# First attention of a five-stage audio tower: the output projection one round later, the denominators read by ScalarE

## The chip, the cores and the metric

The kernel runs on one core of a Trainium2 chip. The metric is the device time of one execution in microseconds. The core has five engines that run side by side and meet at semaphores: TensorE (PE, matmuls), VectorE (DVE), ScalarE (ACT), GpSimd (POOL) and SyncE (SP, which issues DMAs). Matmuls write to PSUM; the other tiles lie in SBUF.

## What is computed

The tower takes 128 x 256 vectors of width 256, condenses blocks of 16 into 2048 tokens, and adds to them, one after the other, a first attention, a first mixture of experts, a second attention and a second mixture of experts. Only the first attention is touched by the change. The reference computes it so, for 128 sequences of 16 tokens and 16 heads of width 16:

```python
Q = (x @ Wq.T + bq).reshape(b, s, H, D)
K = (x @ Wk.T + bk).reshape(b, s, H, D)
V = (x @ Wv.T + bv).reshape(b, s, H, D)
Q = _feature_map(Q)          # elu(t) + 1
K = _feature_map(K)
KV = jnp.einsum('bshd,bshe->bhde', K, V)
K_sum = K.sum(axis=1)
Z = 1.0 / (jnp.einsum('bshd,bhd->bsh', Q, K_sum) + 1e-06)
out = jnp.einsum('bshd,bhde,bsh->bshe', Q, KV, Z)
out = out.reshape(b, s, E)
out = out @ Wo.T + bo
...
h = h + _L0_attn_ref(_layernorm(h, axis=-1), ...)
```

## The kernel before

`build` calls the stages one after another, each a block of its own in which every engine has its own program; at a stage's end all engines meet. The first attention is `stage_attention0`. The 2048 tokens are `NT` = 16 tiles of 128, and each tile runs through a chain of steps. The steps of several tiles are interleaved in rounds: in round p an engine works for tiles p+1, p, p-1, p-2 and p-3, in the order in which its function `step(p)` is written, and `has(p, d)` says whether tile p+d exists. `passes` runs the rounds: 0 to 3 written out, 4 to 13 in a hardware loop of two rounds a turn, 14 to 17 written out again. An engine executes its program strictly in order; what is written behind a waiting instruction waits too. `wait(engine, sem, n)` waits only if n is above zero.

The way of a tile a, with the lines of the kernel before:

1. VectorE normalises the tokens to `a_xn` (`centre`, L634), TensorE transposes them into PSUM, `a_ps_x` (`tokens`, L749), ScalarE copies that to `a_xT` (`take_xT`, L711).
2. TensorE makes queries and keys in `a_ps_qk` (`project_qk`, L759) and values in `a_ps_v` (`project_v`, L766).
3. VectorE adds the biases to `a_qk` (L840) and takes the minimum with zero, `a_low` (L844); ScalarE takes the exponential of it in place (`exps`, L715); VectorE makes `a_q` (L848) and `a_k` (L850) from both. GpSimd spreads the queries by heads to `a_qh`, two instructions a tile (`spread`, L698). VectorE takes the values, `a_v` (L857).
4. TensorE makes scores in `a_ps_s` (`scores`, L778). They are masked into `a_sc`, the first quarter of the partitions by VectorE (`nearby`, L865), the other three by ScalarE with two copies each (`far`, L724).
5. TensorE multiplies by the values and by ones (`values`, L793): `a_ps_o` holds the numerators in its first 256 columns and the denominators in the other 256. It is a single buffer.
6. VectorE adds 1e-6 into `a_den` (L874), inverts it into `a_rden` (L875) and multiplies the numerators, `a_yT` (L876); this is `normed`.
7. TensorE projects `a_yT` into `a_ps_w` (`combine`, L802), and VectorE adds that and the bias `a_bo` to the tokens `h` and takes the statistics of the next norm (`residual`, L881, L883, L609).

TensorE's order in a round is `project_qk(p)`, `scores(p-1)`, `values(p-2)`, `project_v(p)`, `tokens(p+1)`, `combine(p-2)`. VectorE's is `centre(p+1)`, `features_in(p)`, `residual(p-3)`, `features_out(p)`, `nearby(p-1)`, `normed(p-2)`, `take_v(p)`. ScalarE's is `exps(p)`, `far(p-1)`, `take_xT(p+1)`.

Of the kernel before, what the change touches and what calls it, by code (L numbers as in the profile page):

```python
# [638 lines left out]
def stage_attention0(K, weights):  # L639
# [10 lines left out]
    with ExitStack() as ctx:  # L650
# [4 lines left out]
        near = sb("a_near", [P, W])  # L655
        head = sb("a_head", [P, HC])
        ones = sb("a_ones", [P, 2, W])
        xn = sb("a_xn", [P, 2, D])
        xT = sb("a_xT", [P, 2, D])
        qk = sb("a_qk", [P, 2, 4, P])  # L660
# [12 lines left out]
        loaded, masks, blank_set, near_set = weights.loaded, K.sem("a_masks"), K.sem("a_blank_set"), K.sem("a_near_set")  # L673
        norm = norm_sems(K, "a")
        names = ("xn_ready xT_ps xT_ready qk_ps v_ps qk_ready low_in low_ready q_ready k_ready qh_ready v_ready "
                 "s_ps s_near s_far o_ps y_ready w_ps h_ready moved steps").split()
        S = {n: K.sem("a_" + n) for n in names}
        block = ctx.enter_context(nc.Block())

        @block.gpsimd  # L680
        def _(pool):
            batch_mask(pool, same, NPOS, masks, causal=False)
            head_mask(pool, head, HC, D0, masks, 3)
            pool.memset(v[:, :, :, :], 0.0)
            pool.memset(ones[:, :, :], 0.0).then_inc(blank_set, 1)
            pool.wait_ge(blank_set, 1)
            for s in range(2):
                pool.memset(ones[:, s, s * D0:(s + 1) * D0], 1.0)
            for b in range(2):
                last = pool.memset(sc[:, b, :, :], 0.0)  # L690
            last.then_inc(blank_set, 1)

            def spread(a):

                pool.wait_ge(S["q_ready"], a.t + 1)
                wait(pool, S["s_ps"], a.t - 1)
                for c in range(DC):
                    last = pool.tensor_tensor(out=qh[:, a.b, c * HC:(c + 1) * HC, :],  # L698
                                              in0=q[:, a.b, c:c + 1, :].broadcast_to([P, HC, P]),
                                              in1=head[:, :].rearrange("p (h a) -> p h a", a=1).broadcast_to([P, HC, P]), op=ALU.mult)  # L700
                last.then_inc(S["qh_ready"], 1)
            over(pool, 0, NT, spread)

        @block.scalar
        def _(act):
            root_norm(K, act, norm)

            def take_xT(a):
                act.wait_ge(S["xT_ps"], a.t + 1)
                wait(act, S["v_ps"], a.t - 1)  # L710
                act.activation(xT[:, a.b, :], ps_x[:, 0:D], ACT.Copy).then_inc(S["xT_ready"], 1)  # L711

            def exps(a):
                act.wait_ge(S["low_in"], a.t + 1)
                act.activation(low[:, a.b, :, :], low[:, a.b, :, :], ACT.Exp).then_inc(S["low_ready"], 1)  # L715

            def far(a):

                act.wait_ge(S["s_ps"], a.t + 1)
                wait(act, S["o_ps"], a.t - 1)  # L720
                for g in range(1, Q):
                    rows = slice(g * W, (g + 1) * W)
                    for s in range(2):
                        last = act.activation(sc[rows, a.b, :, g * W + s * NPOS:g * W + (s + 1) * NPOS],  # L724
                                              ps_s[a.b][rows, :].rearrange("p (h m) -> p h m", h=H0)[:, :, s * NPOS:(s + 1) * NPOS],
                                              ACT.Copy, scale=near[rows, s * NPOS:s * NPOS + 1])
                last.then_inc(S["s_far"], 1)

            def step(p):
                if has(p, 0):  # L730
                    exps(p)
                if has(p, -1):
                    far(p.at(-1))
                if has(p, 1):
                    take_xT(p.at(1))
            act.wait_ge(near_set, 1)
            act.wait_ge(blank_set, 2)
            take_xT(tile(0))
            passes(act, step)

        @block.tensor
        def _(pe):
# [9 lines left out]
            def project_qk(a):  # L752

                pe.wait_ge(S["xT_ready"], a.t + 1)
                wait(pe, S["qk_ready"], a.t)
                for j, wt in enumerate((wq, wk)):
                    for m in range(DC):
                        for c in range(DC):
                            last = pe.matmul(ps_qk[:, (j * DC + m) * P:(j * DC + m + 1) * P], wt[:, c, m * P:(m + 1) * P],  # L759
                                             xT[:, a.b, c * P:(c + 1) * P], start=(c == 0), stop=(c == DC - 1))  # L760
                last.then_inc(S["qk_ps"], 1)
# [43 lines left out]
            def step(p):  # L805
                if has(p, 0):
                    project_qk(p)
                if has(p, -1):
                    scores(p.at(-1))
                if has(p, -2):  # L810
                    values(p.at(-2))
                if has(p, 0):
                    project_v(p)
                if has(p, 1):
                    tokens(p.at(1))
                if has(p, -2):
                    combine(p.at(-2))
            tokens(tile(0))
            passes(pe, step)

        @block.vector
        def _(dve):
# [45 lines left out]

            def normed(a):

                chain.start(a.t * 2)
                dve.wait_ge(S["o_ps"], a.t + 1)
                wait(dve, S["w_ps"], a.t - 1)
                chain.done(dve.tensor_scalar(out=den[:, a.b, :], in0=ps_o[:, D:2 * D], scalar1=1e-6, scalar2=None, op0=ALU.add))  # L874
                chain.done(dve.reciprocal(rden[:, a.b, :], den[:, a.b, :]))  # L875
                dve.tensor_tensor(out=yT[:, a.b, :], in0=ps_o[:, 0:D], in1=rden[:, a.b, :], op=ALU.mult).then_inc(S["y_ready"], 1)  # L876

# [8 lines left out]
            def step(p):  # L886
                if has(p, 1):
                    centre(p.at(1))
                if has(p, 0):
                    features_in(p)  # L890
                if has(p, -3):
                    residual(p.at(-3))
                if has(p, 0):
                    features_out(p)
                if has(p, -1):
                    nearby(p.at(-1))
                if has(p, -2):
                    normed(p.at(-2))
                if has(p, 0):
                    take_v(p)  # L900
# [21 lines left out]
def head_mask(pool, m, heads, width, sem, n):  # L922

    pool.memset(m[:, :], 1.0).then_inc(sem, 1)
    pool.wait_ge(sem, n + 1)
    pool.affine_select(out=m[:, :], in_=m[:, :], compare_op=ALU.is_ge, fill=0.0, base=0,
                       pattern=[[-width, heads]], channel_multiplier=1).then_inc(sem, 1)
    pool.wait_ge(sem, n + 2)
    pool.affine_select(out=m[:, :], in_=m[:, :], compare_op=ALU.is_ge, fill=0.0, base=width - 1,
                       pattern=[[width, heads]], channel_multiplier=-1).then_inc(sem, 1)  # L930
# [1587 lines left out]
```

## Time and profile before

| | |
|---|---|
| time, median of 3 runs | 1680.97 us (1679.31 to 1681.28) |
| the profiled execution | 1681.01 us, of which the span of the instructions is 1679.3 us |
| first attention, first to last instruction on its tokens | about 340 to 520 us of the span |
| VectorE's `a_qk` of round 3 to that of round 15 | 373.50 to 496.02 us |
| granted share of TensorE's clock over the whole span | 0.933 |

The profile is of one execution. A busy TensorE is not TensorE at its peak, since matmuls are pipelined. PEclk is the share of 2.4 GHz that the chip granted to TensorE, so 0.50 is its low level, 1.2 GHz, and a value between is a mixture of the two. In the timeline the duration of an instruction reaches over the start of the next one on its engine by about 0.1 us, so that a chain is added up from start to start. What stands in brackets is the idle time of the engine ahead of the instruction and what ended it.

### The profile page before, as it was taken

The numbers are of one execution on the slowest core, as the hardware profiler recorded it, in microseconds if no ns is written. First come the engines' busy times: TensorE is split into PE (matmuls) and PEld (weight loads), VectorE is DVE, ScalarE is ACT, GpSimd is POOL, SyncE is SP. The second block draws the span as 40 slices with busy tenths as digits, with TensorE's granted clock in tenths as the row PEclk, the third lists the DMA queues.
The fourth block names the chain that finished last, engine by engine and source line by source line (L and its number), as shares of the span: only waits on it lengthen the run. The fifth ranks groups of instructions, "written<-read, shape, count | busy, mean of one in ns | idle before, by whom it ended". The sixth has DMA issues, their size and how long they took to land. (4 is left out here: it accounts for less than half of the span.)

```text
span 1679.3 us, 29291 instructions
## 1 busy us (share of the span) xinstructions
PE 1404.3 (84%) x9863; PEld 1091.5 (65%) x9863; DVE 1124.6 (67%) x2316; ACT 782.3 (47%) x1431; POOL 766.3 (46%) x429
## 2 busy tenths in 40 slices
PE   3998898957776876766888888888768999999997
PEld 2887787846665543443666766676756677777775
DVE  7999992756664478976787777778536364444445
ACT  3566665533332155652343434343253366666661
POOL 0000000243331069973535455454242779999980
PEclk9999999979996998887999999999859999999999
DMA  4334330000000222516000000000011355665534
GB/s 203 109 142 150 129 134 0 1 1 1 0 0 18 86 81 89 167 59 118 1 1 1 0 0 0 0 0 1 1 52 60 132 209 193 220 222 199 196 137 163
DMA packets 53477, 137.61 MB, mean 82 GB/s; under 512 B 13569, under 2 KB 38497, under 8 KB 47265
## 3 DMA queue, kind: packets, MB, share of 16 engines
q1 hardware_dynamic: 49664, 126.45, 21.9%
q0 software_dynamic: 3744, 10.29, 1.7%
q8 instruction: 38, 0.62, 0.2%
q14 instruction: 31, 0.25, 0.0%
HBM read 118.15 MB, written 18.58 MB: 81 GB/s over the span
## 5 line engine op out<-in xcount | busy, mean ns | idle before, releaser
L1652 POOL TENSOR_TENSOR b_fold<-b_feat 128x1024 f32<-128x1024 f32 x32 | 75.2, 2349 | 218.1 <-ACT b_feat L1692 218.1
L2156 PE MATMUL g_u<-g_xg,w_b 128*128 128x256 bf16 x1518 | 171.5, 274 | 1.7 <-POOL w_b L1246 1.2
L2168 PE MATMUL g_d<-w_b,g_hb 128*128 128x256 bf16 x1116 | 162.5, 275 | 0.0
L2156 PEld LDWEIGHTS g_u<-g_xg,w_b 128*128 128x128 bf16 x1518 | 147.3, 98 | 22.3 <-POOL w_b L1246 1.3
L447 PE MATMUL ps_mean<-x,diag 128*128 128x256 f32 x512 | 118.3, 390 | 46.1 <-ACT diag L406 46.1
L2332 DVE TENSOR_TENSOR g_hf<-g_silu,g_u 128x256 f32<-128x256 f32 x186 | 75.8, 420 | 119.4 <-ACT g_silu L2273 119.0
L1766 PE MATMUL b_ps_f<-wb,b_xb 128*128 128x512 bf16 x576 | 139.5, 389 | 14.2 <-POOL b_xb L1664 11.9
L447 PEld LDWEIGHTS ps_mean<-x,diag 128*128 128x128 f32 x512 | 98.8, 195 | 64.8 <-ACT diag L406 45.9
L1706 ACT ACTIVATE b_fT<-b_ps_t 128x512 f32<-128x512 f32 x128 | 69.3, 592 | 145.9 <-PE b_ps_t L1777 145.9
L1408 POOL TENSOR_TENSOR h<-h,e_rnd 128x512 f32<-128x512 f32 x64 | 133.2, 2117 | 8.5 <-ACT e_rnd L1464 8.5
L2168 PEld LDWEIGHTS g_d<-w_b,g_hb 128*128 128x128 bf16 x1116 | 94.5, 97 | 64.4 <-issue 39.1
L1246 POOL TENSOR_TENSOR w_b<-w_f,w_b 128x2816 bf16<-128x2816 f32 x24 | 132.7, 5528 | 5.3 <-issue 2.7
L1658 POOL TENSOR_TENSOR b_feat<-b_feat,b_frec 128x2048 f32<-128x2048 f32 x32 | 129.6, 4053 | 0.0
L497 POOL TENSOR_TENSOR shift<-shift,pos 128x256 f32<-128x256 f32 x1 | 0.7, 725 | 275.3 <-SPq L473 275.3
L455 PE MATMUL ps_var<-x,diag 128*128 128x256 f32 x512 | 113.2, 379 | 1.7 <-ACT x L411 1.7
L2273 ACT ACTIVATE g_silu<-g_u 128x256 f32<-128x256 f32 x186 | 67.5, 376 | 98.4 <-PE g_u L2156 85.6
L455 PEld LDWEIGHTS ps_var<-x,diag 128*128 128x128 f32 x512 | 97.2, 190 | 15.3 <-ACT x L411 2.1
L698 POOL TENSOR_TENSOR a_qh<-a_q,a_head 128x1024 f32<-128x1024 f32 x32 | 61.4, 1938 | 95.3 <-DVE a_q L848 95.3
L1766 PEld LDWEIGHTS b_ps_f<-wb,b_xb 128*128 128x128 bf16 x576 | 57.3, 100 | 72.8 <-POOL b_xb L1664 12.6
L1692 ACT ACTIVATE b_feat<-b_feat 128x2048 f32<-128x2048 f32 x32 | 61.2, 1911 | 87.4 <-DVE b_feat L1886 87.4
L354 DVE CUSTOM_DVE_ANT_0 prod<-x,wproj 128x256 f32<-128x256 f32 x256 | 89.7, 420 | 10.1 <-DMA x<-in_x 9.9
L2336 DVE TENSOR_TENSOR g_hb<-g_hf,g_hb 128x1280 bf16<-128x1280 f32 x31 | 49.8, 1606 | 69.4 <-ACT g_hb L2281 69.4
(262 smaller groups left out, 3254.4 us busy)
## 6 DMA issues: line engine op xcount, KB each, us to landing
w_f<-in_f_up SPq DMA_DIRECT2D x24, 1408.0 KB
x<-in_x SPq DMA_DIRECT2D x16, 2048.0 KB, 7.6
w_f<-in_f_down SPq DMA_DIRECT2D x24, 640.0 KB
e_grow<-gates SPq DMA_DIRECT2D x8, 1024.0 KB, 4.7
g_xr<-slots SPq DMA_DIRECT2D x23, 260.0 KB, 7.5
slots<-zero SPq DMA_DIRECT2D x1, 5888.0 KB, 22.6
w_f<-expert_outputs SPq DMA_DIRECT2D x8, 512.0 KB, 6.9
e_wu_f<-in_f_up SPq DMA_DIRECT2D x8, 352.0 KB, 5.3
```

What stands on the lines that cost most here:

```text
L354: last = dve.tensor_tensor_reduce(out=prod[:, k, :], in0=x[:, a.k, k * D:(k + 1) * D], in1=wproj[:, :], scale=1.0, scalar=0.0, op0=ALU.mul ...
L447: last = pe.matmul(ps_mean[a.b][:, 0:D], diag[:, a.k, k * P:(k + 1) * P], x[:, a.k, k * D:(k + 1) * D], start=(k == 0), stop=(k == BLK - 1))
L455: last = pe.matmul(ps_var[a.b][:, 0:D], diag[:, a.k, k * P:(k + 1) * P], x[:, a.k, k * D:(k + 1) * D], start=(k == 0), stop=(k == BLK - 1))
L1246: pool.tensor_tensor(out=b[:, slot, 1, 0:up], in0=f[:, s, 0:up], in1=b[:, slot, 0, 0:up], op=ALU.subtract).then_inc(self.low_up, 1)
L1408: pool.tensor_tensor(out=hs, in0=hs, in1=rnd[:, (n.k * NO + j) % 4, :], op=ALU.add).then_inc(S["added"], 1)
L1652: pool.tensor_tensor(out=fold[:, j, :, :], in0=f[:, :, 0:half], in1=f[:, :, half:F1], op=ALU.add).then_inc(S["folded"], 1)
L1658: pool.tensor_tensor(out=f, in0=f, in1=frec[:, s, :].rearrange("p (h a) -> p h a", a=1).broadcast_to([P, 2 * H1, F1]), op=ALU.mult).then_i ...
L1706: act.activation(fT[:, g % 2, j, :, :], ps_t[b][:, :].rearrange("p (h m) -> p h m", h=HG), ACT.Copy).then_inc(S["t_read"], 1)
L1766: last = pe.matmul(out[:, cols], xb[:, a.b, xh, c * P:(c + 1) * P], wb[:, wh, j, c, cols], start=(i == 0), stop=(i == len(parts) - 1))
L2156: last = pe.matmul(ps_u[bank][:, half * SB:(half + 1) * SB], wb[:, slot, wh, w0:w0 + P], x(xh, kc), start=(i == 0), stop=(i == len(parts) ...
L2168: last = pe.matmul(ps_d[n.b][:, a * D:(a + 1) * D], hb[0:w, n.b, hh, c, a * P:(a + 1) * P], wb[0:w, slot, wh, w0:w0 + D], start=(i == 0), ...
L2332: dve.tensor_tensor(out=hf[0:w, n.b, c, :], in0=silu[0:w, c % 2, :], in1=other, op=ALU.mult).then_inc(S["hf_ready"], 1)
```

## The change

Three things are changed, all in `stage_attention0`.

- TensorE: `combine` works for tile p-3 instead of p-2 and stands directly behind `project_qk(p)`; the last tile's follows the rounds.
- VectorE: `residual(p-3)` is written behind `nearby(p-1)`, just ahead of `normed(p-2)`, instead of between `features_in(p)` and `features_out(p)`. The addition of 1e-6 goes from it to ScalarE.
- ScalarE: `denominators(p-2)` reads the denominators from PSUM with 1e-6 as a per-partition bias (`a_eps`, a tile that GpSimd fills once). It is placed between the fourth and the fifth of the six copies of `far(p-1)`. The program has no further load of a function table for it.

```diff
@@ stage_attention0 @@
+        eps = sb("a_eps", [P, 1])
...
+            pool.memset(eps[:, :], 1e-6)
             pool.memset(v[:, :, :, :], 0.0)
@@ scalar @@
-            def far(a):
+            def far(a, quarters):
...
-                for g in range(1, Q):
+                for g in quarters:
...
-                last.then_inc(S["s_far"], 1)
+                if quarters[-1] == Q - 1:
+                    last.then_inc(S["s_far"], 1)
+
+            def denominators(a):
+                act.wait_ge(S["o_ps"], a.t + 1)
+                wait(act, S["y_ready"], a.t - 1)
+                act.activation(den[:, a.b, :], ps_o[:, D:2 * D], ACT.Identity, bias=eps[:, 0:1]).then_inc(S["den_ready"], 1)
 
             def step(p):
                 if has(p, 0):
                     exps(p)
                 if has(p, -1):
-                    far(p.at(-1))
+                    far(p.at(-1), (1, 2))
+                if has(p, -2):
+                    denominators(p.at(-2))
+                if has(p, -1):
+                    far(p.at(-1), (3,))
                 if has(p, 1):
                     take_xT(p.at(1))
@@ tensor @@
                 if has(p, 0):
                     project_qk(p)
+                if has(p, -3):
+                    combine(p.at(-3))
                 if has(p, -1):
                     scores(p.at(-1))
...
                     tokens(p.at(1))
-                if has(p, -2):
-                    combine(p.at(-2))
             tokens(tile(0))
             passes(pe, step)
+            combine(tile(NT - 1))
@@ vector @@
-                chain.start(a.t * 2)
-                dve.wait_ge(S["o_ps"], a.t + 1)
+                chain.start(a.t)
+                dve.wait_ge(S["den_ready"], a.t + 1)
                 wait(dve, S["w_ps"], a.t - 1)
-                chain.done(dve.tensor_scalar(out=den[:, a.b, :], in0=ps_o[:, D:2 * D], scalar1=1e-6, scalar2=None, op0=ALU.add))
                 chain.done(dve.reciprocal(rden[:, a.b, :], den[:, a.b, :]))
...
                     features_in(p)
-                if has(p, -3):
-                    residual(p.at(-3))
                 if has(p, 0):
                     features_out(p)
                 if has(p, -1):
                     nearby(p.at(-1))
+                if has(p, -3):
+                    residual(p.at(-3))
                 if has(p, -2):
                     normed(p.at(-2))
```

The programs of the engines show the same. First TensorE in round 3, the first with an output projection behind it in both kernels; `a_ps_qk` holds queries and keys, `a_ps_s` scores, `a_ps_o` numerators and denominators, `a_ps_v` values, `a_ps_x` transposed tokens and `a_ps_w` the output projection. Before:

```order
L759 MATMUL a_ps_qk<-a_xT,a_wq 128x128 x4
L759 MATMUL a_ps_qk<-a_xT,a_wk 128x128 x4
L778 MATMUL a_ps_s<-a_qh,a_k 32x256 x8
L793 MATMUL a_ps_o<-a_sc,a_v 32x128 x8
L793 MATMUL a_ps_o<-a_sc,a_ones 32x128 x8
L793 MATMUL a_ps_o<-a_sc,a_v 32x128 x8
L793 MATMUL a_ps_o<-a_sc,a_ones 32x128 x8
L766 MATMUL a_ps_v<-a_wv,a_xT 128x256 x2
L749 MATMUL a_ps_x<-ident,a_xn 128x128 x2
L802 MATMUL a_ps_w<-a_wo,a_yT 128x256 x2
```

And the same round now:

```order
L771 MATMUL a_ps_qk<-a_xT,a_wq 128x128 x4
L771 MATMUL a_ps_qk<-a_xT,a_wk 128x128 x4
L814 MATMUL a_ps_w<-a_wo,a_yT 128x256 x2
L790 MATMUL a_ps_s<-a_qh,a_k 32x256 x8
L805 MATMUL a_ps_o<-a_sc,a_v 32x128 x8
L805 MATMUL a_ps_o<-a_sc,a_ones 32x128 x8
L805 MATMUL a_ps_o<-a_sc,a_v 32x128 x8
L805 MATMUL a_ps_o<-a_sc,a_ones 32x128 x8
L778 MATMUL a_ps_v<-a_wv,a_xT 128x256 x2
L761 MATMUL a_ps_x<-ident,a_xn 128x128 x2
```

The two matmuls into `a_ps_w` moved from the end of the round to the place behind the query and key projections, and belong to one tile earlier there.

VectorE in round 3, before:

```order
L840 TENSOR_TENSOR a_qk<-a_ps_qk,a_bqk 128x512
L844 TENSOR_SCALAR a_low<-a_qk 128x512
L881 TENSOR_TENSOR h<-a_ps_w,h 128x256
L883 TENSOR_TENSOR h<-h,a_bo 128x256
L609 BN_STATS moments<-h 128x6
L848 SCALAR_TENSOR_TENSOR a_q<-a_qk,a_low 128x256
L850 SCALAR_TENSOR_TENSOR a_k<-a_qk,a_low 128x256
L865 TENSOR_TENSOR a_sc<-a_ps_s,a_near 32x16x32
L874 TENSOR_SCALAR a_den<-a_ps_o 128x256
L875 RECIPROCAL a_rden<-a_den 128x256
L876 TENSOR_TENSOR a_yT<-a_ps_o,a_rden 128x256
L857 TENSOR_TENSOR a_v<-a_ps_v,a_bv 128x8x2x16
```

And now:

```order
L853 TENSOR_TENSOR a_qk<-a_ps_qk,a_bqk 128x512
L857 TENSOR_SCALAR a_low<-a_qk 128x512
L861 SCALAR_TENSOR_TENSOR a_q<-a_qk,a_low 128x256
L863 SCALAR_TENSOR_TENSOR a_k<-a_qk,a_low 128x256
L878 TENSOR_TENSOR a_sc<-a_ps_s,a_near 32x16x32
L893 TENSOR_TENSOR h<-a_ps_w,h 128x256
L895 TENSOR_TENSOR h<-h,a_bo 128x256
L609 BN_STATS moments<-h 128x6
L887 RECIPROCAL a_rden<-a_den 128x256
L888 TENSOR_TENSOR a_yT<-a_ps_o,a_rden 128x256
L870 TENSOR_TENSOR a_v<-a_ps_v,a_bv 128x8x2x16
```

The residual's three instructions moved from ahead of `a_q` to behind the near scores, and `a_den` is gone from this engine.

## Rows read from the trace of the kernel before

**Rows 1.** The page, whole kernel: busy us, share of the span, instructions.

```profile
PE 1404.3 (84%) x9863; PEld 1091.5 (65%) x9863; DVE 1124.6 (67%) x2316; ACT 782.3 (47%) x1431; POOL 766.3 (46%) x429
```

**Rows 2.** Waits of 357 to 519 us: who for whom, total us, times, longest.

```profile
PE a_ps_w L802 <- DVE a_yT L876: 40.7, 16, 2.8
```

**Rows 3.** Timeline, VectorE's `a_qk`: start us, duration us, engine, line, operation, tiles.

```profile
364.72 0.69 DVE L840 TENSOR_TENSOR a_qk<-a_ps_qk,a_bqk 128x512 f32<-128x512 f32 x1 [1.08 <-PE a_ps_qk L759]
...
373.50 0.69 DVE L840 TENSOR_TENSOR a_qk<-a_ps_qk,a_bqk 128x512 f32<-128x512 f32 x1 [2.35 <-PE a_ps_qk L759]
...
425.40 0.69 DVE L840 TENSOR_TENSOR a_qk<-a_ps_qk,a_bqk 128x512 f32<-128x512 f32 x1 [3.78 <-PE a_ps_qk L759]
...
496.02 0.69 DVE L840 TENSOR_TENSOR a_qk<-a_ps_qk,a_bqk 128x512 f32<-128x512 f32 x1 [2.67 <-PE a_ps_qk L759]
```

**Rows 4.** Timeline, VectorE in one round of the loop.

```profile
434.83 0.69 DVE L840 TENSOR_TENSOR a_qk<-a_ps_qk,a_bqk 128x512 f32<-128x512 f32 x1 [2.35 <-PE a_ps_qk L759]
...
435.56 0.43 DVE L844 TENSOR_SCALAR a_low<-a_qk 128x512 f32<-128x512 f32 x1
...
435.90 0.42 DVE L881 TENSOR_TENSOR h<-a_ps_w,h 128x256 f32 x1
...
436.36 0.42 DVE L883 TENSOR_TENSOR h<-h,a_bo 128x256 f32 x1
...
437.37 0.41 DVE L848 SCALAR_TENSOR_TENSOR a_q<-a_qk,a_low 128x256 f32<-128x256 f32 x1
...
437.69 0.42 DVE L850 SCALAR_TENSOR_TENSOR a_k<-a_qk,a_low 128x256 f32<-128x256 f32 x1
...
438.03 0.67 DVE L865 TENSOR_TENSOR a_sc<-a_ps_s,a_near 32x512 f32<-32x512 f32 x1
...
438.63 0.40 DVE L874 TENSOR_SCALAR a_den<-a_ps_o 128x256 f32<-128x256 f32 x1
439.06 1.75 DVE L875 RECIPROCAL a_rden<-a_den 128x256 f32<-128x256 f32 x1
...
440.85 0.42 DVE L876 TENSOR_TENSOR a_yT<-a_ps_o,a_rden 128x256 f32<-128x256 f32 x1
...
441.68 0.41 DVE L634 TENSOR_SCALAR a_xn<-h,mv,rstd 128x256 f32 x1
```

**Rows 5.** Timeline, TensorE in the same round.

```profile
431.88 1.13 PE L802 MATMUL a_ps_w<-a_wo,a_yT 128*128 128x256 f32 x4 [2.66 <-DVE a_yT L876]
...
434.73 1.07 PE L778 MATMUL a_ps_s<-a_qh,a_k 128*32 128x256 f32 x16
...
437.47 1.13 PE L766 MATMUL a_ps_v<-a_wv,a_xT 128*128 128x256 f32 x4
...
438.44 0.38 PE L749 MATMUL a_ps_x<-ident,a_xn 128*128 128x128 f32 x2
```

**Rows 6.** Timeline: VectorE behind the exponential in round 2, and ScalarE later.

```profile
366.57 0.43 DVE L848 SCALAR_TENSOR_TENSOR a_q<-a_qk,a_low 128x256 f32<-128x256 f32 x1 [0.70 <-ACT a_low L715]
...
436.68 2.50 ACT L724 ACTIVATE a_sc<-a_ps_s,a_near 32x256 f32<-32x256 f32 x6
...
439.21 0.38 ACT L711 ACTIVATE a_xT<-a_ps_x 128x256 f32<-128x256 f32 x1
```

**Rows 7.** Timeline, GpSimd in the round of rows 4.

```profile
437.85 3.86 POOL L698 TENSOR_TENSOR a_qh<-a_q,a_head 128x1024 f32<-128x1024 f32 x2 [5.59 <-DVE a_q L848]
```

**Rows 8.** Timeline of the stage ahead: two inputs in SBUF beside GpSimd.

```profile
300.95 0.73 POOL L502 TENSOR_TENSOR scaled<-centred,gain 128x256 f32<-128x256 f32 x1 [2.60 <-DVE centred L583]
301.08 0.87 DVE L588 TENSOR_TENSOR h<-scaled,shift 128x256 f32 x1 [0.22 <-issue]
```

**Rows 9.** Windows: length, busy us (instructions) of PE, PEld, DVE, ACT, POOL, PEclk, DMA.

```profile
373.50:496.00 122.50, 91.82 (x1276) 76.41 (x1279) 80.71 (x155) 41.93 (x96) 45.89 (x24) 0.92 0.00 1
...
840.00:880.00 40.00, 35.45 (x238) 27.01 (x237) 33.29 (x50) 16.76 (x23) 15.84 (x6) 1.00 0.01 1
```

**Rows 10.** Timeline, the last instruction on the first attention's tokens.

```profile
519.61 0.43 DVE L609 BATCH_NORM_STATS2 moments<-h 128x6 f32<-128x256 f32 x1
```

More of the change, by code:

```diff
@@ L675, in stage_attention0 @@
         names = ("xn_ready xT_ps xT_ready qk_ps v_ps qk_ready low_in low_ready q_ready k_ready qh_ready v_ready "
-                 "s_ps s_near s_far o_ps y_ready w_ps h_ready moved steps").split()
+                 "s_ps s_near s_far o_ps den_ready y_ready w_ps h_ready moved steps").split()
         S = {n: K.sem("a_" + n) for n in names}
```

## Prediction

> **What bounds the kernel now.** I read the page first: over the whole kernel TensorE (PE) is busy 84% and VectorE (DVE) 67% [rows 1], but these are means over stages, so the stage that the change touches has to be read by itself. The list of waits of that stage names the place: TensorE stands still 16 times, 40.7 us in all, for `a_yT`, the quotient that VectorE makes at the end of its part of a round [rows 2]. The timeline of VectorE then gives the length of a round, from one `a_qk` (L840) to the next: 373.50 to 496.02 us is twelve rounds, so 10.21 us each. A quick one, 425.40 to 434.83, takes 9.43 us [rows 3, 4].
>
> One quick round shows the loop that sets this length. VectorE starts `a_qk` at 434.83 and works through to `a_yT`, 440.85 [rows 4]. Only then can TensorE start the output projection (L802), on which it had waited 2.66 us in the round before (431.88); from there to the start of the scores, at 434.73, it does that projection and the next query and key projections, 2.85 us [rows 5]. And VectorE waits 2.35 us for these [rows 4]. So the two engines take turns: some 6.5 us of VectorE, then 3 of TensorE. ScalarE (ACT) and GpSimd (POOL) have slack: 2.50 us of copies and one of 0.38 [rows 6], and 3.86 us of `a_qh` [rows 7]. The clock adds to it: over the twelve rounds the granted share is 0.92 [rows 9], so 16% of the time was spent at 1.2 GHz instead of 2.4, and the mean round is 0.78 us longer than the quick one.
>
> **What the change does to this loop.** TensorE's query and key projections of round p+1 now stand ahead of the output projection, so they no longer wait for `a_yT`. They need only `a_xT`, which ScalarE copies once TensorE has made the transposes. There are then two loops that run beside each other, and the longer one is the round.
>
> *TensorE's loop.* From the scores (434.73) to the end of the transposes (438.44 + 0.38 = 438.82) is 4.09 us; the copy to `a_xT` takes 0.38 with about 0.05 of hand-over on each side; output projection and query and key projections together 2.85, in the other order [rows 5, 6]. That is 7.42 us. ScalarE must keep up: its four first far copies take 4/6 of 2.50 = 1.67 us [rows 6] from the end of the scores; the new denominators wait for the end of the values, about 2.8 us after the scores' start (437.47 less 434.73, plus a hand-over); then 0.83 us for the two copies left. The price of the denominators on ScalarE is not in the trace. The nearest rows are the 0.38 of `a_xT`, the same shape out of PSUM, and a far copy, which reads a per-partition operand as the new instruction does, at 2.50/6 = 0.42 from start to start [rows 6]. I take 0.46, a little over both; were it 0.8, TensorE's loop would still be under 7.9. So `a_xT` could start 2.8 + 0.46 + 0.83 = 4.1 us after the scores, just when the transposes end. TensorE's loop is 7.4 to 7.6 us.
>
> *VectorE's loop,* added up from start to start [rows 4]: `a_qk` 0.73; `a_low` and the wait for ScalarE's exponential 0.43 + 0.70 = 1.13. That wait was covered by the residual and stands open once the residual is moved; the early round without a residual shows it [rows 6]. Then `a_q` 0.32, `a_k` 0.34, near scores 0.60, the residual's three instructions 1.47 (435.90 to 437.37), reciprocal 1.79, quotient with values 0.83, `a_xn` 0.41. The removed addition into `a_den` (438.63 to 439.06, 0.43) is left out. Sum 7.62 us; in every second round the step to `a_xn` is about 0.16 shorter, which makes 7.54. So far both loops would be at about 7.5 us.
>
> *What the residual is moved into.* GpSimd starts `a_qh` 0.48 us after `a_q` starts, with two instructions of 1.93 us each [rows 7, 4], so the first ends 2.41 us after `a_q`. Before, the residual was over when that began. Now its second instruction, `h` plus `a_bo` (L883), is due 0.32 + 0.34 + 0.60 + 0.46 = 1.72 us after `a_q`, in the middle of it. Both inputs of L883 lie in SBUF, and the trace shows what such an instruction does there: L588, the same shape with two inputs in SBUF, started at 301.08 under a GpSimd instruction that ran from 300.95 to 301.68, and ended at 301.95, 0.27 us after it, having taken 0.87 us instead of the 0.42 of L883 today [rows 8, 4]. So L883 will end at 2.41 + 0.27 = 2.68 us after `a_q` instead of 1.72 + 0.42 = 2.14: 0.54 us more, 0.6 if GpSimd's first instruction is somewhat longer than its second. The bounds are 0 (no clash) and 2.5 (it waits for both GpSimd instructions). I take 0.6, as one GpSimd instruction was what L588 waited for. VectorE's loop becomes 8.15 us, and it is the round. Neither engine has then a long wait.
>
> The Trainium skill, SBUF — State Buffer, "Who interferes with whom", speaks against the new place of the residual: a VectorE instruction with two SBUF inputs and a GpSimd instruction that reads SBUF exclude each other for the whole instruction, and the later one waits. The trace agrees, by the 0.87 us above; without that rule and that row the round would be 7.55 us.
>
> *The sum,* against the profiled execution, 1681.01 us with a span of 1679.3. Twelve rounds: 12 x (10.21 - 8.15) = 24.7 us less. The round before them (364.72 to 373.50, 8.78 us [rows 3]) has no residual yet and gets about as long as TensorE's loop without the output projection and with the denominators, 7.4: 1.4 less. The tail, from 496.02 to 519.61 + 0.43, 24.0 us [rows 3, 10], keeps its order of matmuls and stays a chain of quotient, projection and values, so nothing is gained there. VectorE comes to its first quotient later in it (about 7.0 us after `a_qk` instead of 6.0), which costs up to 1.1, and a clock that stays up through it could give back some: I take 0.7 more, between -0.5 and 1.2. The 1e-6 tile costs one tiny memset on GpSimd ahead of `a_sc`, on which the stage's start waits: 0.1. No DMA runs beside the stage that a shorter stage could uncover, and no other stage is touched. In all -24.7 - 1.4 + 0.7 + 0.1 = -25.3: a time of 1655.7, say 1656 us. The profiled execution lies at the median of the runs shown (1680.97), so nothing has to be corrected. Other stages meet the clock's changes at other points, which moves the time by perhaps 1 us.
>
> **Rivals.**
> (a) *L883 is not blocked,* or GpSimd starts late enough. The round is then about 7.6 us (the two loops nearly tie), 12 x 0.55 = 6.6 less: 1649. For it: L883 has never been seen under `a_qh`. Against it: L588.
> (b) *The clock still falls every second round.* Today's drops cost 0.78 a round, 1.6 in every second; TensorE has 0.6 us of slack against VectorE's loop, so 1.0 would be left, six times: 1662. Against it: TensorE will be busy about 7.0 of 8.15 us with no gap over 1 us; in the second attention it is busy 35.45 of 40 us and the granted share is 1.00 [rows 9]. The Trainium skill, TensorE: Matmul & The Clock Gate, "What's actually happening", has activity release the throttle; by that rule the rounds would come out free of drops, as forecast.
> (c) *VectorE is held up more,* by GpSimd's second `a_qh` instruction too, or the statistics and the reciprocal are caught as well. Each costs up to 1.1 a round: 1669. Against it: the reciprocal at 439.06 runs under GpSimd's 437.85 to 441.71 now, and takes its start-to-start 1.79 [rows 4, 7].
> (d) *Slower than before: the clock goes down and stays down in this stage.* TensorE has some 7.0 us of work a round; at 1.2 GHz throughout it would be 14, the round 14.6 and the time 12 x 4.4 = 53 us longer, 1734. It makes the kernel slower from where 38% of TensorE's work in the stage runs at the low level (7.5 + 7.0 x 0.38 = 10.2). Today it is 16%, with longer gaps than are to come, so this is improbable.
> (e) *The change does not do what it says:* the query and key projections wait for something else just as late, such as `a_xT` behind the denominators on ScalarE. If that copy came 2 us later than I count it, the round would be 7.5 + 2 = 9.5 and the time 12 x 1.35 = 16 us more, 1672. The count above leaves no reason for it.
>
> **How the numbers follow.** Forecast 1656 with its own range of 1651 to 1660: 0.58. (a) 0.16, (b) 0.11, (c) 0.06, (d) 0.02, (e) and what I have not seen 0.07. The range for 8 in 10 takes in (a), with the faster bounds of the tail, and (b), and reaches towards (c): 1645 to 1667. A measurement of this kernel can tell about 0.2%, 3.4 us, from no change. Nearly all cases lie further below: faster 0.95, within it 0.02, slower 0.03.
>
> **What would show it.** In the profile of the changed kernel: `a_qk` starts every 8.1 to 8.2 us in the loop, with hardly a wait ahead of it; the addition that is now L883 takes about 1.0 us instead of 0.42 and ends 0.3 after a GpSimd instruction; the wait of VectorE for the exponential is 0.7 us a round; TensorE's wait for `a_yT` shrinks to a fraction of a microsecond in the loop and stays near 3 us in the tail; the granted share over the rounds is near 1.00; the denominators take 0.4 to 0.5 us on ScalarE, with no table load beside them. It would be wrong if the round were under 7.8 (then L883 was free) or over 8.5 us (then another wait has come in).

## The result: 1667.8 us, and the profile after

| | before | after |
|---|---|---|
| median of the runs, us | 1681.12 (1679.31 to 1681.37, 4 runs) | 1667.77 (1667.15 to 1668.53, 4 runs) |
| profiled execution, us | 1681.01 | 1667.71 |
| its span, us | 1679.3 | 1666.0 |

The ratio is 0.9923, with a 95% interval of 0.9906 to 0.994. The kernel is faster by 13 us, about half of the 25 us that were forecast, and the time lies 0.8 us above the range of 1645 to 1667.

The first attention did what it was to do. The list of waits of 345 to 515 us of the kernel after (who waits for whom, total us, times, longest) answers to [rows 2]:

```profile
DVE a_q L861 <- ACT a_low L717: 11.2, 16, 0.7
...
PE a_ps_w L814 <- DVE a_yT L888: 9.1, 7, 2.8
```

TensorE's wait for `a_yT` fell from 40.7 us to 9.1, nearly all of it in the tail. The wait for the exponential that the residual had covered is open, 0.7 us in each of 16 rounds (before, in the first three alone). The next lines are the timeline of the kernel after in one round of the loop (start us, duration us, engine, line, operation, tiles, idle time before and its releaser), answering to [rows 4 to 7]:

```profile
422.59 0.68 DVE L853 TENSOR_TENSOR a_qk<-a_ps_qk,a_bqk 128x512 f32<-128x512 f32 x1
...
424.43 0.43 DVE L861 SCALAR_TENSOR_TENSOR a_q<-a_qk,a_low 128x256 f32<-128x256 f32 x1 [0.70 <-ACT a_low L717]
...
424.93 4.04 POOL L700 TENSOR_TENSOR a_qh<-a_q,a_head 128x1024 f32<-128x1024 f32 x2 [3.93 <-DVE a_q L861]
...
426.10 0.47 ACT L735 ACTIVATE a_den<-a_ps_o,a_eps 128x256 f32<-128x256 f32 x1
426.14 1.08 DVE L895 TENSOR_TENSOR h<-h,a_bo 128x256 f32 x1
...
427.88 1.16 PE L771 MATMUL a_ps_qk<-a_xT,a_wq 128*128 128x128 f32 x8 [0.65 <-ACT a_xT L713]
...
430.13 1.12 PE L814 MATMUL a_ps_w<-a_wo,a_yT 128*128 128x256 f32 x4 [0.20 <-DVE a_yT L888]
...
430.72 0.68 DVE L853 TENSOR_TENSOR a_qk<-a_ps_qk,a_bqk 128x512 f32<-128x512 f32 x1
```

This round is 8.13 us, from 422.59 to 430.72. Over twelve rounds the `a_qk` go from 374.45 to 470.37, 7.99 us each, against 10.21 before. `h` plus `a_bo` takes 1.08 us under GpSimd's `a_qh`, where it took 0.42. The windows view of the stage (length, busy us and instructions of PE, PEld, DVE, ACT, POOL, then PEclk, DMA share, GB/s) has the granted clock at 1.00, where [rows 9] had 0.92:

```profile
370.00:480.00 110.00, 96.50 (x1414) 75.99 (x1416) 93.20 (x160) 53.48 (x123) 55.41 (x28) 1.00 0.00 1
```

So where did the rest go? I put the two traces side by side at the marks between the stages (starts from the timelines; each length is one start less the one ahead):

| stretch | before, us | after, us | difference |
|---|---|---|---|
| start to the first `a_qk` | 351.87 | 352.74 | +0.9 |
| first `a_qk` to the first `f_xn` (first attention and its tail) | 171.99 | 144.97 | -27.0 |
| to the first transposes of `b_xn` (first mixture) | 230.58 | 230.55 | 0.0 |
| from these to the last round's (second attention) | 399.99 | 410.03 | +10.0 |
| to the first `g_xn` | 73.46 | 74.34 | +0.9 |
| to the end of the span | 451.37 | 453.32 | +1.9 |

The change touches no line of the second attention, and yet it takes 10 us back there. Both windows views of that stage, the kernel before and then the kernel after (columns as above):

```profile
754.44:1154.43 399.99, 339.41 (x2178) 255.39 (x2179) 307.28 (x457) 152.88 (x212) 193.43 (x74) 0.97 0.08 14
```

```profile
728.26:1138.29 410.03, 347.45 (x2178) 259.35 (x2179) 323.77 (x457) 153.41 (x212) 188.53 (x74) 0.95 0.07 13
```

The instructions are the same in number on all engines (2178 matmuls, 457 on VectorE), but VectorE is busy 16.5 us more and GpSimd 4.9 us less. The groups by line (count, then busy us and mean ns of one, then the idle time before them) name the pair, of the kernel before:

```profile
L1900 DVE TENSOR_SCALAR b_feat<-b_feat 128x2048 f32<-128x2048 f32 x32 | 46.8, 1461 | 28.8 <-POOL b_feat L1658 28.8
...
L1658 POOL TENSOR_TENSOR b_feat<-b_feat,b_frec 128x2048 f32<-128x2048 f32 x32 | 129.6, 4053 | 0.0
```

and of the kernel after:

```profile
L1912 DVE TENSOR_SCALAR b_feat<-b_feat 128x2048 f32<-128x2048 f32 x32 | 63.7, 1992 | 19.9 <-POOL b_feat L1670 19.9
...
L1670 POOL TENSOR_TENSOR b_feat<-b_feat,b_frec 128x2048 f32<-128x2048 f32 x32 | 124.8, 3900 | 0.0
```

VectorE's bounding of the features of one half and GpSimd's scaling of the other run on SBUF at the same moment. Of the timeline of VectorE and GpSimd in a second round of that loop, the kernel before:

```profile
1072.68 0.42 DVE L1927 TENSOR_TENSOR h<-b_ps_o,h 128x256 f32 x1 [1.70 <-PE b_ps_o L1813]
...
1072.80 3.63 POOL L1658 TENSOR_TENSOR b_feat<-b_feat,b_frec 128x2048 f32<-128x2048 f32 x1
...
1076.90 1.24 DVE L1900 TENSOR_SCALAR b_feat<-b_feat 128x2048 f32<-128x2048 f32 x1
...
1077.01 4.61 POOL L1658 TENSOR_TENSOR b_feat<-b_feat,b_frec 128x2048 f32<-128x2048 f32 x1
```

and the same place of the kernel after, with TensorE:

```profile
1053.01 0.42 DVE L1939 TENSOR_TENSOR h<-b_ps_o,h 128x256 f32 x1 [1.83 <-PE b_ps_o L1825]
...
1053.01 3.62 POOL L1670 TENSOR_TENSOR b_feat<-b_feat,b_frec 128x2048 f32<-128x2048 f32 x1
...
1057.22 3.62 POOL L1670 TENSOR_TENSOR b_feat<-b_feat,b_frec 128x2048 f32<-128x2048 f32 x1
...
1057.23 4.69 DVE L1912 TENSOR_SCALAR b_feat<-b_feat 128x2048 f32<-128x2048 f32 x1
...
1062.77 1.11 PE L1807 MATMUL b_ps_o<-b_v,b_sc 128*128 128x65 f32 x8 [1.63 <-DVEq L1934]
...
1064.93 1.09 PE L1789 MATMUL b_ps_t<-ident,b_feat 128*128 128x128 f32 x8 [1.05 <-DVE b_feat L1912]
```

Before, VectorE was first by 0.11 us (1076.90 against 1077.01): it took 1.24 us, and GpSimd's scaling took 1.0 us longer, 4.61 for 3.62. After, GpSimd is first by 0.01 us: VectorE takes 4.69 us instead of 1.24, and everything queued on it comes 3.4 us later. TensorE then waits 1.63 us ahead of `b_ps_o`, where it had not waited; its next wait, for `b_feat`, was there before as well, and longer (1.37 us, now 1.05). Of the timeline of TensorE in the kernel before, at the same place:

```profile
1080.64 1.00 PE L1795 MATMUL b_ps_o<-b_v,b_sc 128*128 128x65 f32 x8
1083.02 1.09 PE L1777 MATMUL b_ps_t<-ident,b_feat 128*128 128x128 f32 x8 [1.37 <-DVE b_feat L1900]
```

The round, from its transposes of `b_xn` to the next ones, becomes 28.88 us instead of 27.15. There are fifteen such steps, and every second one from the seventh on is longer, five in all (28.97, 29.98, 28.88, 28.88 and 28.73, for four of 27.15 and one of 26.79); these five make the whole 10.0 us. The Trainium skill, SBUF — State Buffer, "Who interferes with whom", has a VectorE `tensor_scalar` in a 2-port mode and a GpSimd instruction exclude each other for the whole instruction, with the later one waiting; the trace agrees, by 4.69 against 1.24 us.

What moved the race is one line higher. VectorE's add to `h` starts 0.12 us ahead of GpSimd's first scaling before, and together with it (1053.01) after; from there each engine needs as long as before to come to the pair (VectorE 4.22 us, GpSimd 4.21). In the trace of before, every one of these adds in the hardware loop starts 0.05 us after the register instruction on its own queue ends; in the trace of after it is 0.16 to 0.17 us in the second round of each turn of the loop (0.40 the first time), and 0.05 in the first. The register instruction itself follows TensorE's last matmul by 0.04 us in both, and nothing in the rows releases the add later. The late start is VectorE's own. What the change did to VectorE ahead of that place is that its program, with the loops written once, is 12 instructions shorter: the eight additions into `a_den`, which are now ScalarE's, and four register instructions that went with them.

### The profile page after: what moved, and what is told of

It is laid out like the page before. It is cut to its first block and busy times, and to the rows that moved or that the text cites. A ratio compares the mean times of both kernels' runs of the same rounds, so it can differ in the third digit from the quotient of the medians.

```text
span 1666.0 us, 29310 instructions
## 1 busy us (share of the span) xinstructions
PE 1409.1 (85%) x9863; PEld 1089.8 (65%) x9863; DVE 1142.8 (69%) x2300; ACT 790.7 (47%) x1447; POOL 763.9 (46%) x430
## 5 line engine op out<-in xcount | busy, mean ns | idle before, releaser
L1778 PE MATMUL b_ps_f<-wb,b_xb 128*128 128x512 bf16 x576 | 145.6, 402 | 14.3 <-POOL b_xb L1676 11.9
L1670 POOL TENSOR_TENSOR b_feat<-b_feat,b_frec 128x2048 f32<-128x2048 f32 x32 | 124.8, 3900 | 0.0
```

Of the source, the lines that this page charges most:

```text
L1670: pool.tensor_tensor(out=f, in0=f, in1=frec[:, s, :].rearrange("p (h a) -> p h a", a=1).broadcast_to([P, 2 * H1, F1]), op=ALU.mult).then_i ...
L1778: last = pe.matmul(out[:, cols], xb[:, a.b, xh, c * P:(c + 1) * P], wb[:, wh, j, c, cols], start=(i == 0), stop=(i == len(parts) - 1))
```

## The experiments

My theory: the loss is the order of that pair on SBUF, flipped by a shift of some 0.1 us in VectorE's program, and no property of the new first attention. The rival: the shorter first attention itself puts the second one into another rhythm (by its clock, or by what it leaves queued), in which case neither the order of the pair nor a few more instructions would matter.

### The pair's order held by a wait

To the kernel after (and, as a control, to the kernel before) this wait is added in GpSimd's part of the second attention, so that its second scaling follows VectorE's first bounding:

```
...
                     low(a.at(1))
+                pool.wait_ge(S["feat_ready"], a.t * 2 + 1)
                 scale(a, 1)
```

> The changed kernel, with one wait added in the second attention: GpSimd's second scaling of a round (b_feat times b_frec, 128x2048) waits until VectorE's first bounding of b_feat (maximum with 1e-12, same size) is done. Theory 1 (in the changed kernel GpSimd gets to SBUF some hundredths of a microsecond ahead of VectorE in every second round, and VectorE stands still for 4.7 us instead of 1.2): the forced order gives back the 11 us lost there, so about 1656 us, rounds of 27.1 us throughout, and no bounding over 1.5 us. Rival (the drops of TensorE's clock in that stage lengthen the rounds, and the lock is their consequence): still 1665 or more, with drops and rounds near 28.9 us.

Measured: 1657.22 us (1656.91 to 1657.51), ratio 0.9849 (0.9833 to 0.9866) to the kernel before. That is 10.5 us less than the change without the wait. Of the timeline of VectorE and GpSimd in this kernel:

```profile
1052.49 1.22 DVE L1913 TENSOR_SCALAR b_feat<-b_feat 128x2048 f32<-128x2048 f32 x1
1053.79 3.62 POOL L1670 TENSOR_TENSOR b_feat<-b_feat,b_frec 128x2048 f32<-128x2048 f32 x1 [1.19 <-DVE b_feat L1913]
1057.45 1.23 DVE L1913 TENSOR_SCALAR b_feat<-b_feat 128x2048 f32<-128x2048 f32 x1 [2.00 <-POOL b_feat L1670]
```

The bounding takes 1.22 us again, and the rounds are 27.1 to 27.9 us from the fifth on. The stage takes 402.62 us (728.17 to 1130.79), so 7.4 of the 10.0 us are back, at a granted clock of 0.95 as without the wait; the wait itself has a price, some 0.4 us a round. The other 3 us of the 10.5 lie in stretches that the wait does not touch, and that differ so between other kernels too. The first attention is unchanged at 7.99 us a round, and the late start of the add to `h` is there as in the change without the wait (0.16 to 0.17 and 0.40 us). So the order of the pair is the cause of the loss, and the late start does harm only through it.

> The kernel before with the same added wait. Theory 1: VectorE was first by 0.10 us anyway, so the order does not change and the time stays at 1681 us, within 2. Rival (the wait itself buys or costs time): another time by more than 3 us.

Measured: 1682.19 us (1680.84 to 1687.43), ratio 1.0006 (0.9993 to 1.0018). Where the order was right already, the wait buys nothing; its rounds are 27.2 to 27.5 us from the fifth to the last but one, 0.2 longer than without it. What the first run gained in this stage is the race's, and not a gain that the wait would give to any kernel.

### The race set off on purpose

Can the kernel before be made to lose the race? Two memsets of 128x32 on VectorE ahead of its first bounding should delay it:

```
...
                 if now:
+                    dve.memset(pad[:, 0, :], 0.0)
+                    dve.memset(pad[:, 1, :], 0.0)
                     bounded(p, 0)
```

> The kernel before with two tiny memsets (128x32) on VectorE just ahead of the first bounding of a round in the second attention, so that it starts some 0.1 to 0.2 us later. Nothing in the first attention is changed. Theory 1: that is enough for GpSimd to be first, VectorE is blocked in every second round at least, and the time rises by 9 to 25 us, to 1690 to 1706, with boundings of 4.4 to 4.7 us. Rival (the order does not matter): 0.2 us a round at most, 1681 to 1684 us.

Measured: 1681.67 us (1678.67 to 1684.86), ratio 1.0002 (0.9991 to 1.0014). This one missed its aim: the two memsets moved the bounding by only 0.05 us, and in the loop VectorE stayed first by 0.05 us. It does not tell the theories apart.

Its trace shows a second race of the same pair. In the second round of the stage GpSimd is first by 1.17 us in the kernel before, in the one after and in some others, and VectorE's bounding takes 3.54 us; in this kernel and some others VectorE is first there by about 0.55 us, the bounding takes 1.68 us, and the first three rounds together take 73.1 us instead of 75.3. Of the timeline of VectorE at that place, the kernel before and then the kernel with 12 memsets (below):

```profile
806.08 3.54 DVE L1900 TENSOR_SCALAR b_feat<-b_feat 128x2048 f32<-128x2048 f32 x1
```

```profile
781.89 1.68 DVE L1915 TENSOR_SCALAR b_feat<-b_feat 128x2048 f32<-128x2048 f32 x1
```

These 2 us are the same in the kernels before and after, so they are no part of the loss, but they are in some of the differences below. What decides this one is not known.

Six memsets of 128x128 (0.87 us in all) set the race of the loop off:

```
...
                 if now:
+                    for i in range(6):
+                        dve.memset(pad[:, i, :], 0.0)
                     bounded(p, 0)
```

> The kernel before with six memsets of 128x128 on VectorE ahead of the first bounding of a round in the second attention; two small ones had moved it by only 0.05 us and it stayed ahead of GpSimd. Theory 1: now GpSimd is first (offset above zero) in all rounds, the bounding takes over 4 us, and the time rises to 1690 to 1712 us with no change in the first attention. Rival (the order alone is harmless, and what costs is where the program lies or TensorE's clock): the memsets' own time, under 1 us a round, hidden or not: 1681 to 1690 us, with boundings over 4 us in the trace.

Measured: 1716.01 us (1712.16 to 1718.82), ratio 1.0203 (1.0178 to 1.0228). Of the timeline of this kernel:

```profile
1071.10 0.87 DVE L1962 MEMSET b_pad<- 128x128 f32 x6
1071.25 3.63 POOL L1659 TENSOR_TENSOR b_feat<-b_feat,b_frec 128x2048 f32<-128x2048 f32 x1
1071.88 4.08 DVE L1901 TENSOR_SCALAR b_feat<-b_feat 128x2048 f32<-128x2048 f32 x1
```

VectorE comes 0.63 us after GpSimd now, the first bounding of a round takes 4.1 us, and from the fourth round on each is 28.5 to 30.3 us where it was 26.8 to 27.2. The add to `h` starts 0.05 us after its register instruction in every round of the loop, so no late start is needed for the loss. The memsets are 0.9 us of this by themselves. The rest is the race and what comes with it: the windows view of this kernel, and then that of the kernel before, show the granted clock of the stage at 0.91 instead of 1.00.

```profile
860.00:1160.00 300.00, 265.17 (x1596) 200.64 (x1615) 251.97 (x399) 109.52 (x155) 129.70 (x54) 0.91 0.00 0
```

```profile
860.00:1120.00 260.00, 227.25 (x1511) 174.75 (x1511) 204.52 (x317) 99.36 (x140) 127.94 (x48) 1.00 0.00 0
```

The first attention of this kernel is that of before (10.11 us a round), so the second one loses with an untouched first: it takes 429.02 us (755.84 to 1184.86), 29.0 more than before. The time lies above the dearest that I had expected, 1712 us; that expectation had no term for a clock that falls. How the 29 us divide between the pair and the clock is not shown.

### Twelve instructions given back

If it is only the count of instructions in VectorE's program, it should be enough to put 12 that do nothing of use ahead of the first attention's loop:

```
...
+            for i in range(12):
+                dve.memset(pad[:, i:i + 1], 0.0)
             dve.wait_ge(near_set, 1)
             dve.wait_ge(blank_set, 2)
```

> The changed kernel with 12 memsets of one column on VectorE, placed while it waits anyway for GpSimd ahead of the first attention. The change took 12 instructions from VectorE's program; this puts as many back, so that its loop in the second attention stands at the same addresses as in the kernel before. Theory 3 (the flip in the second attention comes from where VectorE's program lies: in the second round of each turn the addition of the output projection to h starts 0.17 us after its register instruction, instead of 0.05, and 0.40 the first time): the step is 0.05 again in all rounds, VectorE is first by 0.10 us, no bounding takes over 1.7 us in the loop, and the time is 1654 to 1657 us. Rival (it comes from the shorter first attention, whose end shifts the second against TensorE's clock): nothing changes, 1667 us.

Measured: 1656.07 us (1655.19 to 1659.19), ratio 0.9844 (0.9827 to 0.986). Of the timeline of this kernel at the place:

```profile
1048.69 0.42 DVE L1942 TENSOR_TENSOR h<-b_ps_o,h 128x256 f32 x1 [1.71 <-PE b_ps_o L1828]
1048.81 3.62 POOL L1673 TENSOR_TENSOR b_feat<-b_feat,b_frec 128x2048 f32<-128x2048 f32 x1
...
1052.91 1.23 DVE L1915 TENSOR_SCALAR b_feat<-b_feat 128x2048 f32<-128x2048 f32 x1
1053.01 4.60 POOL L1673 TENSOR_TENSOR b_feat<-b_feat,b_frec 128x2048 f32<-128x2048 f32 x1
```

The add to `h` is again 0.12 us ahead of GpSimd, VectorE wins by 0.10, and the rounds are 27.05 and 27.17 us. The first attention stays at 8.01. Twelve useless instructions make the kernel 11.7 us faster. In the traces the stage gains 12.1 us, of which 2.1 are those of its first three rounds. I asked the same with six, to see whether the number matters:

> The changed kernel with 6 memsets on VectorE instead of 12, so its program in the second attention lies halfway between the two kernels. Theory 3 says that the place decides: the step from the register instruction to the addition to h is either 0.05 in all rounds (then 1656 us) or 0.17 in one of two (then 1667 us), or the late step is at another instruction; if it is 0.05 and the time is 1667, theory 3 is wrong.

Measured: 1655.02 us (1653.09 to 1658.68), ratio 0.9845 (0.9822 to 0.9867), with the same rows in the loop: 0.05 us at the add to `h`, and VectorE first by 0.10. Here the stage's second round is as in the kernel before, and the stage takes 400.57 us against 399.99 before and 410.03 after: this is the cleanest measure of what the race costs. So it need not be the count of before; six less is harmless, twelve less is not. That the late start has to do with where the loop's code comes to lie, and with how VectorE is given its instructions, fits all of these, but no row shows it: it is inferred.

### The parts of the change, one by one

The denominators alone on ScalarE, all else in the order of before. Of the edit against the kernel before, VectorE's part:

```
-                chain.start(a.t * 2)
+                chain.start(a.t)
-                dve.wait_ge(S["o_ps"], a.t + 1)
+                dve.wait_ge(S["den_ready"], a.t + 1)
                 wait(dve, S["w_ps"], a.t - 1)
-                chain.done(dve.tensor_scalar(out=den[:, a.b, :], in0=ps_o[:, D:2 * D], scalar1=1e-6, scalar2=None, op0=ALU.add))
```

> The kernel before with only the denominators moved to ScalarE; output projection and residual stay where they were. VectorE's program has the 12 instructions less of the changed kernel. First attention: VectorE's path from scores to quotient loses 0.43 us and the round falls from 10.2 to 9.8, some 5 us in all. Theory 3: the second attention flips as in the changed kernel and loses 10 to 12 us, so the whole is slower than before, 1685 to 1689 us. Rival (the flip needs the shorter first attention): 1676 us.

Measured: 1698.28 us (1696.53 to 1702.0), ratio 1.0093 (1.0076 to 1.011), dearer than I had expected. Two things add up. The second attention takes 410.05 us (762.98 to 1173.03), with second rounds of 28.7 to 30.0 us and the late add to `h` (0.17 us): the same 12 instructions fewer, the same loss, without a shorter first attention. With the runs above this leaves nothing of the rival. And the first attention is slower, 10.50 us a round. Of its timeline:

```profile
413.92 1.75 DVE L886 RECIPROCAL a_rden<-a_den 128x256 f32<-128x256 f32 x1 [0.27 <-ACT a_den L735]
...
419.14 0.69 DVE L852 TENSOR_TENSOR a_qk<-a_ps_qk,a_bqk 128x512 f32<-128x512 f32 x1 [2.32 <-PE a_ps_qk L771]
...
430.20 0.69 DVE L852 TENSOR_TENSOR a_qk<-a_ps_qk,a_bqk 128x512 f32<-128x512 f32 x1 [4.02 <-PE a_ps_qk L771]
...
442.11 0.69 DVE L852 TENSOR_TENSOR a_qk<-a_ps_qk,a_bqk 128x512 f32<-128x512 f32 x1 [4.89 <-PE a_ps_qk L771]
```

A quick round is only 0.09 us shorter than before (9.34 us for 9.43), although the addition, 0.43 us, is gone from VectorE: its reciprocal now waits up to 0.27 us for ScalarE's `a_den`. Others are 11.06 and 11.91 us, and the granted clock over 378 to 504 us is 0.88 where [rows 9] has 0.92; VectorE's wait for the query and key projections grows with it, from 36.8 to 43.5 us in twelve rounds. Why the clock falls more here is not shown.

The other half alone: TensorE's output projection a round later, the residual at its old place, and the denominators on VectorE:

```
+                if has(p, -3):
+                    combine(p.at(-3))
                 if has(p, -1):
                     scores(p.at(-1))
...
-                if has(p, -2):
-                    combine(p.at(-2))
...
+            combine(tile(NT - 1))
```

> The kernel before with only TensorE's output projection moved one round later; the residual stays between the inputs and outputs of the feature maps and the 1e-6 is added by VectorE. VectorE's program is that of the kernel before. Theory 2: VectorE's loop is 0.43 more than without the addition of 1e-6, about 7.3 us, under TensorE's 7.5, so the round is 7.5 to 7.6 us and the first attention is 31 us shorter. Theory 3: no flip, so the time is 1649 to 1652 us. Rival to theory 3: 1660 us.

Measured: 1649.44 us (1648.76 to 1651.94), ratio 0.981 (0.9793 to 0.9826), the fastest of all, 18.3 us below the full change (10.0 us of that are the second attention's, 6.5 the twelve rounds of the first). Of the timeline of VectorE in this kernel:

```profile
424.34 0.69 DVE L849 TENSOR_TENSOR a_qk<-a_ps_qk,a_bqk 128x512 f32<-128x512 f32 x1 [0.40 <-PE a_ps_qk L767]
...
425.86 0.42 DVE L892 TENSOR_TENSOR h<-h,a_bo 128x256 f32 x1
...
426.86 0.41 DVE L857 SCALAR_TENSOR_TENSOR a_q<-a_qk,a_low 128x256 f32<-128x256 f32 x1
...
428.12 0.40 DVE L883 TENSOR_SCALAR a_den<-a_ps_o 128x256 f32<-128x256 f32 x1
...
431.59 0.69 DVE L849 TENSOR_TENSOR a_qk<-a_ps_qk,a_bqk 128x512 f32<-128x512 f32 x1 [0.17 <-PE a_ps_qk L767]
```

The round is 7.45 us: the residual stands in the gap in which ScalarE makes the exponential, `a_q` (426.86) starts with no wait ahead of it, `h` plus `a_bo` takes 0.42 us as GpSimd is not yet at work, and the addition into `a_den` costs VectorE 0.43 us that it has. The second attention is that of before (27.04 and 27.15 us), with VectorE's program at its old length.

The full change with only the residual put back, without and with the 12 memsets:

```
+                if has(p, -3):
+                    residual(p.at(-3))
                 if has(p, 0):
                     features_out(p)
                 if has(p, -1):
                     nearby(p.at(-1))
-                if has(p, -3):
-                    residual(p.at(-3))
```

> The changed kernel with VectorE's residual at its old place, between the inputs and the outputs of the feature maps; the output projection one round later and the denominators on ScalarE stay. Theory 2 (in the first attention VectorE's loop is the round, and holds 0.65 us for the addition of h and a_bo blocked by GpSimd and 0.70 us of open waiting for the exponential): both go, the addition takes 0.42 us, and the round falls from 8.0 us to TensorE's loop, 7.5 to 7.6 us, with a wait of TensorE for a_xT left. Rival (TensorE's loop is the round already): the round stays at 8.0 us. The total depends on which way the second attention falls: 1650 or 1662 us.

> The changed kernel with the residual at its old place and with the 12 memsets on VectorE. Theories 2 and 3 together: rounds of 7.55 us in the first attention and no flip in the second, 1649 to 1652 us, below both kernels. If theory 3 is wrong: 1660 us as without the memsets.

Measured: 1660.35 us (1659.07 to 1661.55), ratio 0.9865 (0.9849 to 0.9882), without the memsets, and 1653.48 us (1649.28 to 1654.05), ratio 0.9831 (0.9815 to 0.9848), with them. Both have rounds of 7.55 us in the first attention; the one without has second rounds of 28.50 to 29.92 us in the second attention, the one with them 27.14 to 27.16 (the last 26.79). The time with them lies 1.5 us above the range that I had expected. So the residual's new place costs 0.44 us a round (7.99 less 7.55), 5.3 us in twelve. The medians say 7.4 without the memsets and 2.6 with them. In the pair without memsets, only the kernel with the residual at its old place has the quicker first three rounds of the second attention, 2.1 us; and the runs of one kernel spread by 1.4 to 4.8 us. And the denominators on ScalarE buy nothing even where the round is short: 7.55 us against the 7.45 of the kernel that leaves them on VectorE.

## Why the prediction was wrong, and where it held

*What bounds the kernel and the two loops that take its place: right.* The turn-taking of TensorE and VectorE is gone with the order of TensorE's work; the run that changes only that order shows it. TensorE's loop was put at 7.4 to 7.6 us; with the residual at its old place the round is 7.45 and 7.55.

*VectorE's loop with the residual moved: it is the round, as described.* 8.15 us was forecast, 7.99 measured. The wait for the exponential is 0.70 us (0.70), `h` plus `a_bo` under `a_qh` 1.08 us (about 1.0), the denominators on ScalarE 0.47 (0.46), the clock 1.00. TensorE's wait for `a_yT` is 0.12 and 0.20 us in the loop and up to 2.8 in the tail, as described. The first attention and its tail gave 27.0 us, where I had summed to 25.3. The terms are not all as forecast: the twelve rounds gave 26.6 for 24.7; the round before them 1.4 for 1.4; the one before that, at which I had put nothing, took 9.88 us instead of 8.41 (8.4 in the kernel with the wait, but 9.9 in the one with six large memsets, whose first attention is that of before, so this is not the change's); and the tail took 23.5 us instead of 24.0, where I had put 0.7 more.

*The step that failed is "no other stage is touched",* and with it the "perhaps 1 us" for the other stages. The second attention gave back 10.0 us. I had asked only which transfers and which clock could differ there. I had not asked whether two of its engines race: its rounds hold a pair of long SBUF instructions on VectorE and GpSimd, 0.11 us apart, in which the order is worth 1.7 to 2.8 us a round. The trace of before showed how near the two stand; that the change would move one of them by 0.12 us, it did not show. With the order back, by 12 or 6 memsets, the kernel takes 1656.07 and 1655.02 us, beside the forecast of 1656. That it is so close is in part luck, as the terms above miss by up to 1.9 us each, and the other stretches vary by as much; but without the 10.0 us the time would have been 1657.8 us, inside the range.

*The rivals.* (a), no blocking, did not come: `h` plus `a_bo` took 1.08 us. (b), a clock that still falls, did not: 1.00. (c) gave the right time, 1669 for 1667.8, by the wrong place: the same lock, but in another stage and with another pair. (d) and (e) did not come. For (a) to (e) I had looked in the stage that is changed and nowhere else.

*What stays open.* Why the add to `h` starts 0.12 us later is not settled beyond its tie to VectorE's count of instructions. The last two rows of the table of stretches are 0.9 and 1.9 us longer after, for a reason that is not known; in the kernel with 12 memsets they are 72.3 and 454.7 us (before 73.5 and 451.4), and in the one with only TensorE's order changed 73.5 and 453.6, so they vary by some 3 us in kernels that do not lose the race either.

## What to carry to other kernels

Before "no other stage is touched" is written down, look in the stages behind for pairs on VectorE and GpSimd that start on SBUF within a few tenths of a microsecond of each other, and price the other order; where it is dear, hold it by a semaphore (here 0.2 to 0.4 us a round against some 2 in every second one). When a change has parts, run them apart: here the reordering on TensorE alone gives 32 us, the full change 13 (10 of the difference are the race). And work moved off an engine gains nothing where that work stood in a gap or beside another loop just as long: the residual covered a wait of 0.7 us, and its move opened it.

## What the hardware did that I had not expected

Twelve instructions less in VectorE's program make one instruction of a later loop start 0.12 us later (0.17 for 0.05 us behind its register instruction), in one of two rounds, in the same way in all four kernels that have twelve less (the full change, that with the wait, that with the residual back, and the denominators alone), and in none of those with six less or none.

A lead of 0.1 us decides 3.4 us of VectorE's time, and the two sides pay differently: when GpSimd is second, its 3.62 us become 4.61; when VectorE is second, its 1.24 become 4.69.
